# q and k stacks of a linear-attention kernel filled by transfers inside SBUF, and x held in three buffers

**Trace summary.** The page is one execution under the profiler, slowest core; times in us unless marked ns, Lnnn a source line. Parts: engine busy times, 40 slices in busy tenths (PEclk is TensorE's granted clock), DMA queues, the critical chain, the costliest instruction groups (busy, mean ns, idle before and its releaser), DMA issues.

```text
span 1039.0 us, 32049 instructions
## 1 busy us (share of the span) xinstructions
PE 944.6 (91%) x10074; PEld 772.4 (74%) x10075; DVE 780.4 (75%) x2205; ACT 661.3 (64%) x1297; POOL 626.5 (60%) x564
## 2 busy tenths in 40 slices
PE   6879999999999999999998708989999999999995
PEld 3557767777777777778777506879999999999994
DVE  6668879888988899889988683556666666666663
ACT  8657867887778877887784415535555555555552
POOL 2125666786778777777684551365655656565655
PEclk9989999999999999999999859999999999999998
DMA  5925986457755666566654752456555655655554
GB/s 157 209 56 130 293 180 164 128 166 189 169 140 161 176 174 144 157 171 174 162 123 126 268 167 47 70 76 99 87 97 84 99 97 88 99 87 97 89 94 51
DMA packets 127244, 138.86 MB, mean 134 GB/s; under 512 B 12400, under 2 KB 120304, under 8 KB 126512
## 3 DMA queue, kind: packets, MB, share of 16 engines
q1 hardware_dynamic: 100288, 101.45, 39.2%
q0 software_dynamic: 25680, 35.01, 18.6%
q10 hardware_dynamic: 1184, 1.18, 0.4%
HBM read 71.08 MB, written 66.53 MB: 132 GB/s over the span
## 4 chain that ended last, share of the span: by engine, by line
PE 64%; DMA 13%; issue 7%; DVE 6%; POOL 4%; ACT 3%; SPq 2%; POOLq 0%; DVEq 0%; ACTq 0%
PE pF L490 14%; PE pS L490 8%; PE pU L490 7%; PE pA L490 7%; DMA qk_parts<-qkhl 6%; PE pO L596 5%; PE pO L490 4%; DMA kst<-qk_parts 3%; PE pS L572 3%; PE pS L575 3%; DMA out<-yt,to_token 3%; PE pU L605 2%; PE pO L590 2%; POOL expert_in L1588 2%; SPq L416 2%
## 5 line engine op out<-in xcount | busy, mean ns | idle before, releaser
L1683 POOL DMA_INDIRECT out<-yt,to_token x135 | 217.4, 1610 | 180.1 <-DVE yt L1539 92.8
L1139 DVE SCALAR_TENSOR_TENSOR ahl<-pS,ahl 128x512 f16<-128x512 f32 x240 | 161.6, 684 | 44.8 <-ACT ahl L880 42.3
L880 ACT ACTIVATE ahl<-pS 128x512 f16<-128x512 f32 x240 | 141.9, 604 | 59.9 <-PE pS L575 58.1
L1588 POOL DMA_INDIRECT expert_in<-xn,cur x128 | 129.1, 1009 | 37.1 <-issue 34.9
L1062 ACT ACTIVATE g<-pS,b1s 128x256 f32<-128x256 f32 (+1 forms) x140 | 57.2, 462 | 89.7 <-PE pS L490 89.7
L490 PE MATMUL pS<-gT,w1s 128*128 128x256 f16 (+1 forms) x840 | 96.2, 271 | 3.0 <-DVE gT L1500 2.2
L1505 DVE TENSOR_TENSOR ghl<-g,ghl 128x1024 f16<-128x1024 f32 (+1 forms) x68 | 82.9, 1220 | 20.9 <-ACT ghl L1087 20.9
L490 PE MATMUL pF<-w2s,ghl 128*128 x816 | 95.2, 273 | 2.2 <-issue 1.3
L490 PE MATMUL pF<-xT,was 128*128 128x512 f16 x384 | 94.3, 383 | 3.0 <-DVE xT L1144 2.5
L572 PE MATMUL pS<-cbs 128*128 128x512 bf16 x240 | 91.3, 380 | 6.0 <-DMA kst<-qk_parts 5.5
L1550 POOL TENSOR_TENSOR rs<-ve,cfs 128x4 f32<-128x4 f32 x31 | 32.2, 1040 | 106.4 <-DVE ve L1109 106.3
(11 more groups left out here) (195 smaller groups left out, 2220.7 us busy)
## 6 DMA issues: line engine op xcount, KB each, us to landing
xg<-expert_in SPq DMA_DIRECT2D x64, 260.0 KB, 3.1
qk_parts<-qkhl SPq DMA_DIRECT2D x32, 512.0 KB, 2.9
qst<-qk_parts SPq DMA_DIRECT2D x96, 128.0 KB
kst<-qk_parts SPq DMA_DIRECT2D x48, 256.0 KB
xs<-x SPq DMA_DIRECT2D x16, 512.0 KB
xr<-x SPq DMA_DIRECT2D x16, 512.0 KB, 4.8
out<-x SPq DMA_DIRECT2D x16, 512.0 KB, 3.2
expert_in<-pads SPq DMA_DIRECT2D x16, 260.0 KB, 4.3
```

Of the source, the lines that this page charges most:

```text
L880: nc.scalar.activation(ahl[:, b % 2, 0, n * 4 * C:(n + 1) * 4 * C], score_bank(fr, n)[:], ACT.Relu).then_inc(sc_hi, 1)
L1139: V.scalar_tensor_tensor(ahl[:, b % 2, 1, cols], score_bank(fr, n)[:], 0.0, ahl[:, b % 2, 0, cols], ALU.max, ALU.subtract).then_inc(sc_lo, 1)
L1588: G.indirect_dma_start(xg_dram, bass.IndirectOffsetOnAxis(ap=cur[:, qp, 2 * b + t:2 * b + t + 1], axis=0), xn2[:, qp, b], None).then_inc(s ...
L1683: G.indirect_dma_start(out, bass.IndirectOffsetOnAxis(ap=to_token[:, c % 2, s:s + 1], axis=0), yt[:, c % 2, s], None, compute_op=ALU.add). ...
```

**Old kernel.**

| what | value |
|---|---|
| time, median of 3 | 1041.76 us (1036.29 to 1045.92) |
| the profiled execution | 1040.87 us, span 1039.0 us |
| TensorE busy | 944.6 us, 91% |
| VectorE, ScalarE, GpSimd busy | 75%, 64%, 60% |
| one settled step, 314 to 348 us: TensorE busy, granted clock | 33.06 us of 34.00, 1.00 |
| DMA share of the same step | 0.62, 162 GB/s |
| chain that ended last: TensorE, DMA | 64%, 13% |

**Computes.**

```python
# x: (4, 2048, 256) f32; 16 heads of 16; 8 experts, top 2
h = layernorm(x)
q, k = elu(h @ Wq + bq) + 1, elu(h @ Wk + bk) + 1
v = h @ Wv + bv
# per head, causal: s_i = sum_(j<=i) k_j v_j^T, z_i = sum_(j<=i) k_j
o_i = (q_i s_i) / (q_i z_i + 1e-6)
x = x + o @ Wo + bo
h = layernorm(x)
e1, e2 = top_k(h @ router_w.T, 2)          # p1, p2: softmax of the two logits
x = x + sum(p_n * (gelu(h @ w1[e_n].T + b1[e_n]) @ w2[e_n].T + b2[e_n]))
```

**Modification.** Transfers inside SBUF and one x tile.

The DRAM buffer goes. SyncE's queue copies rows of `qkhl` straight into the stacks, in 24 transfers for q and 12 for k in each step, since 128 partitions of `qkhl` hold four pairs of heads and each goes to its own slot: the high q rows as soon as the high halves are there, then the low ones, then k in the same order. Each side counts the transfers of its stacks (`q_in`, `k_in`), and ScalarE waits for those of the step before it overwrites `qkhl`. One tile `xs` with three buffers takes the place of `xs` and `xr`, x is loaded once, and that load stands behind the store of the output rows.

```diff
+XB = 3
+Q_LOADS, K_LOADS = 24, 12
...
 def build(nc, x, wqkvo, bqk, bv, bo, rw, w1, b1, w2, b2, cf, ch, cb, out):
...
-        xs = sb("xs", [P, B, D], F32, att)
-        xr = sb("xr", [P, 2, B, D], F32, att)
+        xs = sb("xs", [P, XB, B, D], F32, att)
...
@@ -370,50 +371,49 @@
                 i, _ = front_of(j, c)
                 r, _ = front_of(j, c - 2)
                 fr, ro, nx = front and real(j, c), real(j, c - 2), front and real(j, c + 1)
-                lead = fr and c < 2
-                if nx:
-
-                    sp.wait_ge(xn_done, 4 * i + 4)
-                    sp.dma_start(xs[:], x_steps[bass.ds(i + 1, 1)].rearrange("i p b d -> p (i b) d")).then_inc(x_in, 16)
                 if ro:
                     sp.wait_ge(x1_done, 4 * r + 4)
                     sp.dma_start(out_steps[bass.ds(r, 1)].rearrange("i p b d -> p (i b) d"), x1[:]).then_inc(x1_out, 16)
+                if nx:
+                    if c >= 2:
+
+                        sp.wait_ge(xn_done, 4 * (i - 2) + 4)
+                    sp.wait_ge(ln1_st, 4 * i + 4)
+                    sp.dma_start(xs[:, (c + 1) % XB], x_steps[bass.ds(i + 1, 1)].rearrange("i p b d -> p (i b) d")).then_inc(x_in, 16)
                 if fr:
                     par = c % 2
-                    sp.dma_start(xr[:, par], x_steps[bass.ds(i, 1)].rearrange("i p b d -> p (i b) d")).then_inc(xr_in[par], 16)
-
-                    rows = qk_dram[par].rearrange("t (h k) p n -> t h (k p) n", h=2)
-                    def send(t, sent):
-                        sp.wait_ge(qk_hi, 4 * i + 2 * t + 2)
-                        sp.wait_ge(qk_lo, 4 * i + 2 * t + 2)
-                        if c >= 2 and t == 0:
-
-                            sp.wait_ge(stack_in[par], 144 * (j + c // 2))
-                        sp.dma_start(qk_dram[par, t].rearrange("m p n -> p m n"), qkhl[:, t]).then_inc(sent, 16)
-
-                    if lead:
-                        send(0, q_out)
-                        send(1, k_out)
-                    for t, sent in enumerate((q_out, k_out)):
-                        if not lead:
-                            send(t, sent)
-                        sp.wait_ge(sent, 16 * i + 16)
-                        if t == 0 and c >= 2:
-
-                            sp.wait_ge(sc_ps, 16 * (i - 1))
-                        elif t == 0:
-                            sp.wait_ge(wsplit_lo, 4)
-                            sp.wait_ge(qst_zero, 2)
-                        for part in range(3):
-                            if t == 1:
-                                src = rows[1, part // 2].rearrange("(a r) n -> r a n", r=2 * HD)
-                                sp.dma_start(kst[2 * HD * part:2 * HD * (part + 1), par], src).then_inc(stack_in[par], 16)
-                                continue
-                            src = rows[0, part % 2].rearrange("(a e d) n -> e d a n", e=2, d=HD)
-                            for e in range(2):
+                    def q_rows(part):
+                        for e in range(2):
+                            for a in range(PAIRS // KC):
                                 r0 = 2 * HD * part + HD * e
-                                sp.dma_start(qst[r0:r0 + HD, par, :, e], src[e]).then_inc(stack_in[par], 16)
+                                p0 = 2 * HD * a + HD * e
+                                lo = KC * (part % 2)
+                                sp.dma_start(qst[r0:r0 + HD, par, a::PAIRS // KC, e],
+                                             qkhl[p0:p0 + HD, 0, lo:lo + KC]).then_inc(q_in[par], 16)
+
+                    def k_rows(part):
+                        for a in range(PAIRS // KC):
+                            lo = KC * (part // 2)
+                            sp.dma_start(kst[2 * HD * part:2 * HD * (part + 1), par, a::PAIRS // KC],
+                                         qkhl[2 * HD * a:2 * HD * (a + 1), 1, lo:lo + KC]).then_inc(k_in[par], 16)
+
+                    if c >= 2:
+
+                        sp.wait_ge(sc_ps, 16 * (i - 1))
+                    else:
+                        sp.wait_ge(wsplit_lo, 4)
+                        sp.wait_ge(qst_zero, 2)
+                    sp.wait_ge(qk_hi, 4 * i + 2)
+                    q_rows(0)
+                    q_rows(2)
+                    sp.wait_ge(qk_lo, 4 * i + 2)
+                    q_rows(1)
+                    sp.wait_ge(qk_hi, 4 * i + 4)
+                    k_rows(0)
+                    k_rows(1)
+                    sp.wait_ge(qk_lo, 4 * i + 4)
+                    k_rows(2)
                 if c == 1 and front:
                     sp.wait_ge(w1_lo, 1)
...
-                        pe.wait_ge(stack_in[sp_], 144 * (j + (c - 1) // 2 + 1))
+                        pe.wait_ge(q_in[sp_], 16 * Q_LOADS * (j + (c - 1) // 2 + 1))
+                        pe.wait_ge(k_in[sp_], 16 * K_LOADS * (j + (c - 1) // 2 + 1))
                     if not fr and b == 0 and n >= 2:
...
-                    nc.scalar.activation(xn[:, b], xs[:, b], ACT.Identity, bias=sh1[:, b:b + 1], scale=rs1[:, b:b + 1]).then_inc(xn_done, 1)
+                    nc.scalar.activation(xn[:, b], xs[:, i % XB, b], ACT.Identity, bias=sh1[:, b:b + 1], scale=rs1[:, b:b + 1]).then_inc(xn_done, 1)
...
                     if c >= 1:
-                        act.wait_ge(q_out if m < 2 else k_out, 16 * i)
+                        if m < 2:
+                            act.wait_ge(q_in[1 - par], 16 * Q_LOADS * (j + (c - 1) // 2 + 1))
+                        else:
+                            act.wait_ge(k_in[1 - par], 16 * K_LOADS * (j + (c - 1) // 2 + 1))
                     nc.scalar.activation(qkhl[:, m // 2, m % KC], feature_rows(m, par), ACT.Copy).then_inc(qk_hi, 1)
...
-                    V.bn_stats(st1[:, b], xs[:, b]).then_inc(ln1_st, 1)
+                    V.bn_stats(st1[:, b], xs[:, i % XB, b]).then_inc(ln1_st, 1)
...
@@ -1180,17 +1184,15 @@
                     V.tensor_tensor(aT[:, 1].rearrange("p k n -> p (k n)"), pA[:, 0:KC * C], aT[:, 0].rearrange("p k n -> p (k n)"),
                                     ALU.subtract).then_inc(aT_lo, 1)
-                def residual(s, b, buffer):
+                def residual(s, b):
                     g = 4 * s + b
-                    s_par, s_half = (c - 1) % 2, j + (c - 1) // 2
                     dve.wait_ge(wo_ps, g + 1)
                     if b == 0:
-                        dve.wait_ge(xr_in[s_par], 16 * (s_half + 1))
                         if c >= 2:
                             dve.wait_ge(x1_out, 16 * s)
                             dve.wait_ge(xn2_done, 4 * s)
-                    V.scalar_tensor_tensor(x1[:, b], pA[:, D:2 * D], 1.0 / WS, xr[:, buffer, b], ALU.mult, ALU.add).then_inc(x1_done, 1)
+                    V.scalar_tensor_tensor(x1[:, b], pA[:, D:2 * D], 1.0 / WS, xs[:, s % XB, b], ALU.mult, ALU.add).then_inc(x1_done, 1)
                     stats2(s, b)
```

**Forecast.** TensorE was taken as the limit, its waits for the k stack bounding the gain at about 5.5 us; with up to 3 us lost at the start, the sum was a gain of 0 to 5 us: 1038 us, within 1026 to 1068.

**Outcome.** The kernel now needs 10.9% more time.

The kernel with the change takes 1155.42 us (1148.76 to 1157.28) against 1041.55 us before (1036.22 to 1045.93): a ratio of 1.109, 95% interval 1.1057 to 1.1123. It is 11% slower, where a gain of 0 to 5 us was forecast, and it lies far outside the range (1026 to 1068 us).

What follows compares the result with a forecast made beforehand.

Steps and rivals of the forecast that it cites:

- the strongest way to slower: Settled step: 36 transfers at 0.6 us end at 350.1, scores wait about 3.4 us in 15 steps; 1093 us, chance 0.30.
- the rival: Slower outcome: 36 issues on one queue at 0.6 us each delay the next scores; 1093 us, slower by over 1% 0.30.
- the sum: Whole kernel: stacks in at about the same time or somewhat earlier, up to 3 us lost at first; gain 0 to 5 us.
- the term of the issue: SyncE's queue, settled step: 24 q transfers at 0.43 us end at 338.9, 12 k at 0.45 us end at 344.3.
- the price of being late: First score of a settled step: late stacks cost only the wait, about 3.4 us in each of 15 steps.
- the start: Start of the kernel: the 36 issues have nothing to hide them, counted as up to 3 us lost.
- The later load of x: In each step: the single load comes about 9 us later and should still be ahead of its statistics.
- the bound on the gain: TensorE's six waits for the k stack up to 600 us: faster filling can directly give at most about 5.5 us.

**Why the prediction was wrong.**

**The main cause.** Each step issues 36 transfers one after the other on one queue, and the scores of the next step can't begin before the last has landed. From q's high half being ready to the last issue this takes 24.8 us (0.69 us each), plus 1.7 us to land; TensorE has only 21.1 us of other work there (312.46 to 333.60 in one step), so it stands idle 5.4 us in a settled step of 40.9 us, which was 34.0. With nine transfers inside SBUF carrying the same bytes, from other data, the kernel took 1027.64 us; with 36 of which q's carried half the bytes, 1156.35 us; with the change itself, 1155.42 us; and with the nine loads of the kernel before cut into 36, all through DRAM, 1198.96 us. So it is the number of issues in a row, and not the bytes or the way through SBUF.

**Right: where the limit could come from.** The forecast named the issue of 36 transfers on one queue as the only thing added and as the strongest way to slower, with 1093 us at 0.6 us an issue. The mechanism is the one that was measured. But it was given to the rival and not to the sum, and the range ended at 1068 us, short of the rival's own time, though slower by over 1% had a chance of 0.30.

**Wrong: the term of the issue.** The step that failed is "at the median 0.43 us of a q load, 24 end at 338.9, and 12 more at 0.45 us end at 344.3". Those figures belong to loads from DRAM. Inside SBUF an issue took 0.59 us in the median and 0.69 us from start to start, so the 36 take 24.8 us and not the 16 forecast; of the 9 us between, some 5.5 are the dearer issue and 3.6 the step from the median to the spacing. (The forecast's sum is also off by a tenth: 24 times 0.43 us from 328.5 is 338.8; nothing hangs on it.) Put into the same sum: 328.5 + 24.8 + 1.7 is 355.0 us, 5.3 us behind the 349.7 us at which the scores began; the trace has a wait of 5.36 us. The rows of before already held a larger figure, and the forecast used it for its rival alone: six q loads in 3.35 us are 0.56 us each. For a row of issues the spacing counts, and not the median of one issue. At the 0.51 us that 24 small loads from DRAM took each (12.15 / 24), 36 would have ended 18.4 us after 328.5, and with 1.7 us to land at 348.6, just in time: the forecast hung on about 0.2 us an issue (0.69 against 0.51), times 36.

**Wrong: the price of being late.** The forecast's way to slower counted the wait alone, 3.4 us in each of 15 steps. A late stack costs more than the wait. In the kernel after TensorE idles 5.36 us before the scores, and the windows view of the 2.54 us after that shows a granted clock of 0.50, where a settled step before had 1.00. That stretch alone takes some 1.3 us more (half of 2.54 us), and it stands on the same loop, as TensorE computes the next step's q behind it: the span from the first score to the ready q is 14.4 us (298.01 to 312.39) where it was 12.9 us (315.53 to 328.46). Over the whole kernel TensorE's same instructions take 24.3 us longer, and its granted clock is 0.935 against 0.969.

The windows view of the kernel after (us, then busy us and instructions of PE, PEld, DVE, ACT and POOL, then the granted clock, DMA share and GB/s):

```profile
306.00:338.50 32.50, 26.65 (x358) 21.79 (x355) 26.52 (x82) 21.15 (x41) 23.23 (x22) 1.00 0.43 115
338.96:341.50 2.54, 2.54 (x11) 1.81 (x12) 0.86 (x2) 1.08 (x3) 1.10 (x2) 0.50 0.26 95
```

These are the two levels of TensorE's clock, 2.4 and 1.2 GHz; a run of idle time stands before the fall. "TensorE: Matmul & The Clock Gate" of the Trainium skill, in its part on the clock gate, gives the same two levels, half rate after idleness; the trace agrees, with 1.00 and 0.50.

**Wrong by a factor: the start.** Up to 3 us were counted for it. The first two steps' 72 issues stand in one row from 22.3 to 71.4 us. The load of a weight slice stands behind them in the queue and is issued at 71.49 in place of 47.79 us; ScalarE waits for it, until 74.52 in place of 56.48 us, and the third step starts 18.6 us later than before. So the row was paid for by what stood behind it, which the forecast hadn't counted. No run moved this load to another place, so what the start costs without it is open.

**Right: x.** The later load of x was to do no harm. With the x part alone the kernel took 1038.12 us, a ratio of 0.9962.

**Wrong, but without effect: the bound on the gain.** It was put at 5.5 us, the waits that bear the name of the k stack. With nine transfers inside SBUF the kernel gained 15.7 us (1027.64 against 1043.32 us of the kernel before, measured beside it), while the x part alone measured 5.2 us of gain (1038.12 us). 6.5 us of the span of the nine came from the start (39.9 us between the second and third step, in place of 46.4), where TensorE's waits that bear the stacks' name came to 0.9 us in the kernel before: there too it was the weight slice that ScalarE had sooner, at 49.78 in place of 56.48 us. A shorter row was worth more there than the waits in the stacks' name showed.

**The sum.** 18.6 us at the start, 71.0 us more of TensorE's waits for the stacks (76.5 against 5.5) and some 14 times 1.3 us of half clock make 108 us, of the 111.5 us by which the span grew. With eight of the issues moved to a second queue and the 36 transfers unchanged, the waits fell to 43.2 us and the time to 1108.45 us, which puts the loss in the row of issues and not in the transfers. How much of the dearer issue lies in the source and how much in the target being in SBUF was not measured apart.

**What to carry to other kernels.**

Count the transfers that one queue must issue between the moment the data is ready and the moment it is needed, and multiply by the spacing of issues of the same kind in a trace, start to start; bytes and traffic saved don't pay for it. A detour through DRAM that reshapes the data in a few large transfers can beat many direct ones. Where the direct way has to be taken, spread the issues over time or queues, and look at what the first step, which has nothing to hide them behind, will pay, and at which other loads stand behind the row in the same queue.

**What the runs showed of the hardware.**

- The time to issue a transfer went by its two ends far more than by its size: 0.59 to 0.60 us in the median inside SBUF for 16, 32, 64 and 256 KB (0.68 us for 128 KB), and 0.42 to 0.45 us from DRAM for 32, 64, 128 and 256 KB.
- How soon the last transfer let TensorE go after its issue ended did not go by SBUF or DRAM: in the steps looked at it took 1.67 us for 64 KB inside SBUF and 1.49 us for 64 KB from DRAM. The 5.2 us of the kernel before belong to three loads of 256 KB from DRAM.
- Issuing eight of the 36 transfers of a step from a second queue, with the same bytes, took the kernel from 1155.42 to 1108.45 us. "DMA: Bandwidth & Descriptors" of the Trainium skill, in its rules for kernel authors, says that spreading transfers over issuing engines saves only the issue time; the run agrees, and here the issue time was where the loss lay.
